# A feed-forward kernel with routed experts: the row transposes of the next tile move from before the gate's matmuls to behind them

## What was changed

In a step, the row transposes of the next tile are issued after the gate's matmuls instead of before the wait that precedes them; the transposes of the activation follow at once.

```diff
                 if base_before is not None:
                     down(s - 2, b % 2, base_before)
-                if source:
-                    transpose_h(s + 1, b + 1, source)
                 pe.wait_ge(htlo_done, s + 1)
                 at_least(pe, prod_done, s)
                 if chunks is not None:
                     pe.wait_ge(lo_done, chunks)
                 up_or_gate(s, b % 2, base, I, ps_g, gate_done, LOGITS if with_router else 0)
+                if source:
+                    transpose_h(s + 1, b + 1, source)
                 if not isinstance(s, int) or s > 0:
                     transpose_act(s - 1)
                 up_or_gate(s, b % 2, base, 0, ps_u, up_done)
```

## The computation

```python
def _silu_mul(gu, inter):
    return jax.nn.silu(gu[:, :inter]) * gu[:, inter:]

x = x + _L0_xattn_ref(ctx_512, _layernorm(x), W, b)     # sigmoid(si + sj + b) mixed with the normed x
h = _layernorm(x)                                       # 2048 x 512, then E, K, I, SI = 16, 4, 352, 1408
topk_w, topk_idx = jax.lax.top_k(softmax(h @ gate_w.T), K)      # 4 of 16 experts for a token
combine = (one_hot(topk_idx, E) * (topk_w / topk_w.sum(-1))[..., None]).sum(1)
shared = _silu_mul(h @ shared_gate_up.T, SI) @ shared_down.T * sigmoid(h @ shared_gate_vec.T)
for each expert e:
    acc += (_silu_mul(h @ w_gu[e].T, I) @ w_d[e].T) * combine[:, e, None]
x = x + shared + acc
```

## Where the time went without the edit

| what | value |
|---|---|
| time, median of three executions | 955.87 us (955.05 to 956.75) |
| span of the profiled execution | 953.2 us |
| PE busy | 917.9 us (96%) |
| DVE busy, ACT busy | 468.7 us (49%), 382.7 us (40%) |
| chain that ended last, by engine | PE 92%; DVE 4%; DMA 2%; issue 1%; ACT 1% |
| its largest lines | ps_y, ps_g and ps_u: 30%, 27%, 27%; ps_at 5%; ps_ht 4% |
| row transposes (ps_ht, line 973) | 292 from h_ring, 64 from hn_ring, in fours |
| copy ht_hi from ps_ht (line 388) | 89 times, median 598 ns |
| PE waiting for at_lo, in the whole span | 1.9 us, 2 times |

### Profiler output for the unedited kernel

One profiled execution on the slowest core, in us unless ns is written; L12 is line 12 of the kernel. 1 busy time (PEld: TensorE's weight loads), 2 busy tenths in 40 slices (PEclk: granted clock), 3 DMA queues, 4 the chain that ended last, 5 costly groups with the idle time before them and its releaser, 6 DMA issues.

```text
span 953.2 us, 21706 instructions
## 1 busy us (share of the span) xinstructions
PE 917.9 (96%) x5296; PEld 848.5 (89%) x5297; DVE 468.7 (49%) x957; ACT 382.7 (40%) x695; POOL 338.7 (36%) x413
## 2 busy tenths in 40 slices
PE   5599999999999999999999999999999999999994
PEld 4589899999999999999999999999999999999993
DVE  6876545556765655444544244443344334444221
ACT  5555455322422233222454345454445444554331
POOL 3321210000007775213344444444444444444442
PEclk9999999999999999999999999999999999999998
DMA  8543242311111154644775576764676566674443
GB/s 327 195 169 115 108 159 60 114 41 44 45 35 44 45 147 125 111 81 87 161 176 121 124 168 168 168 165 85 164 169 164 97 155 173 161 175 77 78 77 45
DMA packets 57535, 117.31 MB, mean 123 GB/s; under 512 B 9440, under 2 KB 9472, under 8 KB 57504
## 3 DMA queue, kind: packets, MB, share of 16 engines
q0 software_dynamic: 20896, 43.24, 25.7%
q1 hardware_dynamic: 35024, 70.57, 22.9%
q10 hardware_dynamic: 1584, 3.15, 0.9%
HBM read 80.60 MB, written 36.33 MB: 123 GB/s over the span
## 4 chain that ended last, share of the span: by engine, by line
PE 92%; DVE 4%; DMA 2%; issue 1%; ACT 1%; SPq 0%; POOL 0%; POOLq 0%; ACTq 0%; DVEq 0%
PE ps_y L960 10%; PE ps_y L961 10%; PE ps_y L962 10%; PE ps_g L960 9%; PE ps_g L962 9%; PE ps_g L961 9%; PE ps_u L960 9%; PE ps_u L961 9%; PE ps_u L962 9%; PE ps_at L990 5%; PE ps_ht L973 4%; DMA acc<-in_x 1%; DVE stats L537 1%; DVE acc L559 1%; DVE rstd L581 1%
## 5 line engine op out<-in xcount | busy, mean ns | idle before, releaser
L615 DVE TENSOR_TENSOR at_lo<-ps_at,at_hi 128x384 fp32r<-128x384 f32 x136 | 75.9, 558 | 344.8 <-ACT at_hi L394 344.2
L960 PE MATMUL ps_u<-weights,ht_hi 128*128 (+1 forms) x544 | 187.4, 344 | 0.0
L960 PE MATMUL ps_g<-weights,ht_hi 128*128 (+2 forms) x544 | 184.8, 340 | 1.4 <-DVE act_buf L621 0.7
L1176 POOL DMA_INDIRECT out_rows<-y_ring,scatter_row x72 | 114.3, 1587 | 200.3 <-ACT y_ring L413 128.2
L961 PE MATMUL ps_g<-weights,ht_hi 128*128 (+2 forms) x544 | 177.3, 326 | 0.0
L962 PE MATMUL ps_g<-weights,ht_lo 128*128 (+2 forms) x544 | 177.2, 326 | 0.0
L961 PE MATMUL ps_u<-weights,ht_hi 128*128 (+1 forms) x544 | 176.1, 324 | 0.0
L962 PE MATMUL ps_u<-weights,ht_lo 128*128 (+1 forms) x544 | 176.0, 323 | 0.0
L960 PE MATMUL ps_y<-weights,at_hi 128*128 (+3 forms) x408 | 162.1, 397 | 2.4 <-DVE at_lo L615 1.9
L961 PE MATMUL ps_y<-weights,at_hi 128*128 (+3 forms) x408 | 161.0, 395 | 0.0
L962 PE MATMUL ps_y<-weights,at_lo 128*128 (+3 forms) x408 | 159.9, 392 | 0.0
(11 more groups left out here) (156 smaller groups left out, 1237.5 us busy)
## 6 DMA issues: line engine op xcount, KB each, us to landing
stage<-in_gu SPq DMA_DIRECT2D x80, 352.0 KB, 4.9
h_ring<-h_transposed SPq DMA_DIRECT2D x48, 256.0 KB, 2.7
stage<-in_dn SPq DMA_DIRECT2D x40, 256.0 KB, 4.3
out_rows<-acc SPq DMA_DIRECT2D x16, 256.0 KB, 2.3
h_rows<-hn_ring SPq DMA_DIRECT2D x16, 256.0 KB, 2.0
h_transposed<-ht_ring SPq DMA_DIRECT2D x16, 256.0 KB, 2.3
out_rows<-acc POOLq DMA_DIRECT2D x16, 256.0 KB, 4.1
stage<-in_dn SPq DMA_DIRECT2D x20, 192.0 KB, 4.3
```

What stands on the lines that cost most here:

```text
L615: v.tensor_tensor(at_lo[:, :], ps_at[:, 0:len(DOWN) * P], at_hi[:, :], ALU.subtract).then_inc(atlo_done, 1)
L960: pe.matmul(dst, lhs_hi, rhs_hi, start=start, stop=False)
L1176: pool.indirect_dma_start(out, bass.IndirectOffsetOnAxis(ap=scatter_row[:, b, 0:1], axis=0), y_ring[:, b, :], None, bounds_check=TOKENS + ...
```

## Forecast, written ahead of the run

The prediction took TensorE to bound the kernel where the change acts (chain of waits 92% PE). From 955.9 us it took 7.0 for saved returns and added 0.8: about 949.7 us, range 947.0 to 954.0.

## Measured

Change in run time: +0.36%.

The changed kernel takes 959.12 us (median of 5 runs, 958.58 to 959.64) against 955.87 us: ratio 1.0036, 95% interval 1.0024 to 1.0048. It is slower by about 3.3 us. The profiled execution spans 957.9 us against 953.2; the times of one kernel scatter by one to two us, so the traces' difference of 4.7 us overstates the 3.3 us, and an amount read from two traces is good for a place and its order of size.

A forecast was written before the change was run, and what follows sets the result against it.

The forecast's parts named there:

- main term: One return from transposes to matmuls goes away per step, in 15 first-stage and 73 gathered-tile steps: 88 x 0.08 = 7.0 us saved.
- each return costs about 0.08 us: First two gate matmuls start 0.24 us apart after row transposes, 0.16 us after the down projection; the difference is the return's cost.
- the conversions keep up in the steady steps: ht_hi starts when row transposes end; at_lo keeps some 0.24 of 0.49 us slack; about 1 us of new waits in all.
- The slower case that the prediction named: ACT half a microsecond late in most steps: 0.26 us wait in each of 88, near 972 us; slower by over 0.2%: 0.08.
- without idle time: Where the change acts, TensorE's matmuls inside a step follow each other with no idle time; the chain of waits is 92% PE.
- slower by over 0.2%: Outcome for the whole kernel, given chance 0.08, against 0.83 for faster by over 0.2% and 0.09 for within 0.2%.

## Looking back

### Why the prediction was wrong

The prediction was 949.7 us, with a range of 947.0 to 954.0; the kernel took 959.12, against 955.87 before. Its main term, a saving of 7.0 us, does not exist, and it missed losses of 1.8 us in the first stage and 1.0 us among the experts.

1. **The step that failed: "each return costs about 0.08 us", 7.0 us in 88 steps.** The prediction took it that TensorE loses this time whenever it returns from transposes to matmuls, and that one return per step goes away. It was read from the starts of the first two gate matmuls behind the row transposes, 0.24 us apart instead of 0.16. The 0.08 us are not a switch between kinds of instruction. They are the rest of the transposes: four of them take 0.44 us, 0.11 each, and the record of the matmul behind them starts 0.08 us before they are through. With each of the four issued singly between the gate's matmuls, three more returns in a step, the stretch from the gate's start to the activation's transposes took 2.38 us, against 2.37 with all four behind the gate. The Trainium skill, page Perfetto Trace Analysis, section Tensor Engine Instruction (MATMUL, LD_WEIGHTS), says that the start which the profiler reports for a TensorE instruction is that of its data prefetch, and that its end is estimated; the 0.03 us between a single transpose's recorded start and that of the matmul behind it agree with that. The rows of before held the answer: a line of four transposes is 0.60 us long, and each of them 0.27 us (count, then ns least, median, most):

```profile
L973 PE MATMUL ps_ht<-ident,h_ring x292: 270/272/275, 443.7 to 930.2; 128*128 128x128 f32 x146
```

That puts their starts (0.60 - 0.27) / 3 = 0.11 us apart, and four of them take 0.44 us, not 0.36. So the distance between two starts tells the cost of the first between plain matmuls, but not for a matmul right behind a transpose.

2. **So there was nothing to gain.** Fifty-eight steady expert steps took 391.24 us before and 391.07 us after, where 58 x 0.08 = 4.6 us less were forecast. The mean record of the gate's matmuls on line 960 did fall, from 340 to 329 ns, and TensorE's busy time stayed at 918 us: the 0.08 us went into the distance between the row transposes and those of the activation.

3. **Right: the conversions keep up in the steady steps.** The copy ht_hi does start only when the row transposes end, and the low part of the activation was ready 0.25 us ahead of the down projection's first weight load, where 0.24 was predicted. TensorE's waits for it rose from 1.9 to 2.5 us only. The slower case that the prediction named, this slack used up in most steps, did not come about.

4. **Missed, and the largest single loss in the traces: the first step.** The prediction took TensorE to run without idle time wherever the change acts. In the first steps it does not. Before the change the transposes of the second tile filled time in which TensorE waited for the first tile's conversion, and ScalarE had copied that second tile by 37.3 us. Now ScalarE waits for it until 40.02 us, idle for 3.10 us, and the copy stands ahead of the first silu in its program; the silu's table load of 1.28 us, the silu and the product come after it, and the second gate starts at 43.17 us instead of 41.75. With the old order in that step alone the second gate started at 41.85 us, and step 15 at 140.82 us instead of 143.09 (140.18 before). By the measured time that kernel gave back 0.8 to 1.4 us, which is not clear of noise. With TensorE kept busy ahead of the first gate by four unused transposes, and ScalarE served as late, nothing came back (959.15 us). Moving the rows of the first stage alone cost 1.8 us of measured time (ratio 1.0017, 1.0008 to 1.0026). That ScalarE's late copy is the way from the one to the other is read from the traces; its order was not changed by itself.

5. **Missed: less idle time filled later in the first stage.** In step 12 the gate-to-gate time goes from 7.15 to 7.66 or 7.67 us in each of the four kernels that move the first stage's rows there. The row transposes now stand between gate and silu, which starts 3.54 us after its step's gate instead of 3.05; the weight splitting and the product follow it, and the next gate waits 0.67 us for the product. Before, the row transposes filled that wait. This is read from the traces; it was not undone by itself.

6. **Missed: the ends of the experts' loops.** At the entry of the last loop TensorE waits 0.75 us with no cause that the profile shows, and that step takes 7.75 us instead of 6.98. Behind that loop a wait of the same kind grows from 0.47 to 0.91 us. Moving the gathered tiles' rows alone cost 1.0 us of measured time (ratio 1.0011, 1.0002 to 1.0020), by the traces most of it there. With all seven transposes of a step ahead of the gate the step took 6.76 us, and the wait was gone. It goes with the place of the transposes; by what mechanism is open.

In sum, the change saves nothing per step because a return costs nothing (391.24 and 391.07 us for 58 steps). It costs 1.8 us in the first stage, by the traces mainly because ScalarE copies the second tile 3.3 us later (40.02 us instead of 36.70), and 1.0 us among the experts, when the two are timed apart; together the loss is 3.3 us. The prediction gave "slower by over 0.2%" a chance of 0.08, for another reason than the ones found.

### What to carry to other kernels

A gap between two recorded starts on TensorE isn't yet the cost of what stands between them: measure from one plain matmul, across the whole group, to another plain matmul, in both orders, and check it against the count times the spacing inside the group; here 7 x 0.11 = 0.77 us accounts for the two groups of transposes in a step, together or apart. In this kernel the short, independent transposes were free just ahead of a wait, in the start-up. Before moving such instructions one should follow what their consumer has in its program right behind them: here a copy that was not urgent stood first in ScalarE's order and held back the urgent silu. Start-up steps deserve a reading of their own, since the slack of the steady state does not hold in them.

### What was not expected of the hardware

- The record of a matmul behind a 128x128 transpose starts 0.03 us after the transpose's own start, though the transpose adds 0.11 us to the time until the matmul after it.
- In the first step, after a wait of 10.3 us, the gate's matmuls (370 columns) start 0.31 us apart, and later 0.17 us apart. That is the lower (1.2 GHz) and the upper (2.4 GHz) level, though the granted clock of these stretches reads 1.00 throughout: where it did read 0.50, in the middle of one other trace, gate matmuls of 352 columns stood 0.29 us apart instead of 0.16. The faster pace set in between 38.0 and 40.9 us, in one and the same order of the first step at 38.2, 39.3 and 39.9 us in different kernels. With the rows ahead of the gate the second gate moved with it, from 41.75 to 42.33 us; with the rows behind the gate it stood at 43.17 to 43.19 us, bound by ScalarE, and the pace rose only after those transposes, at 40.0 to 40.9 us. But the pace is not what the change lost by: the four kernels with the old order in the whole first stage start step 15 at 140.09 to 140.32 us, the one with the late rise first, and the three with the new order at 142.89 to 143.09.
- At the entry of a loop TensorE stood 0.75 us without a visible cause, the step taking 7.75 to 7.78 us in four kernels, with no transfer of code under way, and not at all with the same instructions in another order.
